# Three-pass weighings in four of five steps of each head, with low parts made on GpSimd

## What was changed

Steps 0, 1, 3 and 4 of the first 15 heads weigh in three passes over parts, except their tiles of 128 queries, which stay one fp32 product; for this the 128-wide tile of steps 0 and 4 moves to the end of the step's columns, so that the parts of `prob` are 896 wide there. The parts of v now cover all 8 key tiles. The subtractions that make the low parts of q, k, v and wq move from VectorE to GpSimd, whose queue takes them between its powers for the root mean squares. The parts of wo are kept once and not twice; they are made one head later. The exponential waits for the weighing three steps back in every case.

```diff
--- before.py
+++ after.py
@@ -31,28 +31,29 @@
 
 
 HEAD_STEPS = (
-    ((0, 0, 0, 512), (0, 3, 512, 128), (0, 1, 640, 384)),
+    ((0, 0, 0, 512), (0, 1, 512, 384), (0, 3, 896, 128)),
     ((1, 0, 0, 512), (1, 1, 512, 512)),
     ((0, 2, 0, 256), (1, 6, 256, 256)),
     ((1, 2, 0, 512), (1, 3, 512, 512)),
-    ((1, 4, 0, 512), (1, 7, 512, 128), (1, 5, 640, 384)),
+    ((1, 4, 0, 512), (1, 5, 512, 384), (1, 7, 896, 128)),
 )
 STEP_WIDTH = (1024, 1024, 512, 1024, 1024)
 
-STEP_MASKS = (((0, 1, 128), (512, 2, 128)), (), ((0, 2, 256),), (), ((0, 1, 128), (512, 2, 128)))
+STEP_MASKS = (((0, 2, 512), (896, 1, 128)), (), ((0, 2, 256),), (), ((0, 2, 512), (896, 1, 128)))
 
 STEP_ADDS = (
-    ((0, (0, 128), 0, "copy"), (0, (128, 512), 128, 640), (0, (384, 512), 512, None)),
+    ((0, (0, 128), 0, "copy"), (0, (128, 512), 128, 512), (0, (384, 512), 896, None)),
     ((1, (0, 512), 0, 512),),
     ((0, (256, 512), 0, None), (1, (256, 512), 256, None)),
     ((1, (0, 512), 0, None), (1, (0, 512), 512, None)),
-    ((1, (0, 512), 0, None), (1, (128, 512), 640, None), (1, (384, 512), 512, None)),
+    ((1, (0, 512), 0, None), (1, (128, 512), 512, None), (1, (384, 512), 896, None)),
 )
 NSTEP = len(HEAD_STEPS)
 STEPS = NSTEP * H
 
-PARTED = (3,)
-assert all(kt < HALF for i in PARTED for _, kt, _, _ in HEAD_STEPS[i])
+
+PARTED = (0, 1, 3, 4)
+PART_WIDTH = (896, 1024, 0, 1024, 896)
 
 LAST_STEP = (2, 4)
@@ -161,7 +162,7 @@
         wq_raw = sb("wq_raw", [P, DC, G * HD])
         wq_hi, wq_lo = sb("wq_hi", [P, DC, G * HD], F32R), sb("wq_lo", [P, DC, G * HD], F32R)
         wo_raw = sb("wo_raw", [P, G, D])
-        wo_hi, wo_lo = sb("wo_hi", [P, 2, G, D], F32R), sb("wo_lo", [P, 2, G, D], F32R)
+        wo_hi, wo_lo = sb("wo_hi", [P, G, D], F32R), sb("wo_lo", [P, G, D], F32R)
         gammas = sb("gammas", [P, 2])
         causal = sb("causal", [P, 2, P])
         q_square = sb("q_square", [P, T])
@@ -172,7 +173,7 @@
         k_norm = sb("k_norm", [P, KVH, T])
         v_all = sb("v_all", [P, KVH, NT, HD])
         kT_hi, kT_lo = sb("kT_hi", [P, 2, T], F32R), sb("kT_lo", [P, 2, T], F32R)
-        v_hi, v_lo = sb("v_hi", [P, 2, HALF, HD], F32R), sb("v_lo", [P, 2, HALF, HD], F32R)
+        v_hi, v_lo = sb("v_hi", [P, 2, NT, HD], F32R), sb("v_lo", [P, 2, NT, HD], F32R)
         capped = sb("capped", [P, 3, 1024])
         prob = sb("prob", [P, 3, 1024])
         prob_hi, prob_lo = sb("prob_hi", [P, 2, 1024], F32R), sb("prob_lo", [P, 2, 1024], F32R)
@@ -411,12 +412,62 @@
                                     pattern=[[0, 2], [1, P]], channel_multiplier=-1).then_inc(mask_made.sem, 1)
             nc.gpsimd.iota(expert_id[:], pattern=[[1, NE]], base=0, channel_multiplier=0,
                            allow_small_or_imprecise_dtypes=True).then_inc(expert_id_done.sem, 1)
-            for t in range(len(UNITS)):
+            def lo(out, whole, hi):
+                return nc.gpsimd.tensor_tensor(out, whole, f32(hi), ALU.subtract)
+
+            def q_lo(j, b):
+                cols = slice(b * QB, (b + 1) * QB)
+                pool.wait_ge(q_hi_done.sem, q_hi_done.at(NB * j + b))
+                lo(qT_lo[:, j % 2, cols], q_norm[:, b, :], qT_hi[:, j % 2, cols]).then_inc(q_split.sem, 1)
+
+            def k_lo(g, b):
+                cols = slice(b * QB, (b + 1) * QB)
+                pool.wait_ge(k_hi_done.sem, k_hi_done.at(NB * g + b))
+                lo(kT_lo[:, g % 2, cols], k_norm[:, g, cols], kT_hi[:, g % 2, cols]).then_inc(k_split.sem, 1)
+
+            def v_lo_part(g):
+                pool.wait_ge(v_hi_done.sem, v_hi_done.at(g))
+                lo(v_lo[:, g % 2], v_all[:, g], v_hi[:, g % 2]).then_inc(v_split.sem, 1)
+
+            def wq_lo_part(g):
+                pool.wait_ge(wq_hi_done.sem, wq_hi_done.at(g))
+                lo(wq_lo[:], wq_raw[:], wq_hi[:]).then_inc(wq_split.sem, 1)
+
+            def rinv(t):
                 pool.wait_ge(q_var_done.sem, q_var_done.at(t))
                 if t >= 1:
 
                     pool.wait_ge(q_spread.sem, q_spread.at(NB * (t - 1) + NB - 1))
                 nc.gpsimd.tensor_tensor(q_rinv[:], q_var[:], minus_half[:], ALU.pow).then_inc(q_rinv_done.sem, 1)
+
+            rinv(0)
+            rinv(1)
+            for b in range(NB):
+                k_lo(0, b)
+            rinv(2)
+            for j in range(2):
+                for b in range(NB):
+                    q_lo(j, b)
+            v_lo_part(0)
+            rinv(3)
+            rinv(4)
+            wq_lo_part(0)
+            rinv(5)
+            for h in range(H):
+                g, hg = divmod(h, G)
+                if 2 <= h + 1 < H:
+                    q_lo(h + 1, 0)
+                    q_lo(h + 1, 1)
+                if g + 1 < KVH and hg == 0:
+                    k_lo(g + 1, 0)
+                    k_lo(g + 1, 1)
+                if h + 2 < H:
+                    rinv(nth(h + 2))
+                if g + 1 < KVH and hg == 1:
+                    wq_lo_part(g + 1)
+                if g + 1 < KVH and hg == 2:
+                    v_lo_part(g + 1)
+
 
 
             for step in range(2):
@@ -474,11 +525,10 @@
                 nc.scalar.activation(kT_hi[:, g % 2, cols], k_norm[:, g, cols], ACT.Copy).then_inc(k_hi_done.sem, 1)
 
             def v_hi_part(g):
-
-                act.wait_ge(v_copied.sem, v_copied.at(1))
+                act.wait_ge(v_copied.sem, v_copied.at(NT // 2 - 1))
                 if g >= 2:
                     act.wait_ge(weighted.sem, weighted.at(NSTEP * G * (g - 1) - 1))
-                nc.scalar.activation(v_hi[:, g % 2], v_all[:, g, 0:HALF, :], ACT.Copy).then_inc(v_hi_done.sem, 1)
+                nc.scalar.activation(v_hi[:, g % 2], v_all[:, g], ACT.Copy).then_inc(v_hi_done.sem, 1)
 
             def x_hi_part(b):
                 cols = slice(b * QB, (b + 1) * QB)
@@ -497,9 +547,9 @@
 
             def wo_hi_part(g):
                 act.wait_ge(wo_in.sem, wo_in.at(g))
-                if g >= 2:
-                    act.wait_ge(out_projected.sem, out_projected.at(4 * G * (g - 1) - 1))
-                nc.scalar.activation(wo_hi[:, g % 2], wo_raw[:], ACT.Copy).then_inc(wo_hi_done.sem, 1)
+                if g >= 1:
+                    act.wait_ge(out_projected.sem, out_projected.at(4 * G * g - 1))
+                nc.scalar.activation(wo_hi[:], wo_raw[:], ACT.Copy).then_inc(wo_hi_done.sem, 1)
 
             def tanh(n):
                 w = STEP_WIDTH[n % NSTEP]
@@ -522,15 +572,12 @@
                     act.wait_ge(q_normed.sem, q_normed.at(NB * (len(FRONT) - 1) + 1))
                 if n >= 3:
                     act.wait_ge(added.sem, added.at(last_add(n - 3)))
-                    if not is_parted(n - 3):
-                        act.wait_ge(weighted.sem, weighted.at(n - 3))
-                    else:
-                        act.wait_ge(prob_split.sem, prob_split.at(parted(n - 3)))
+                    act.wait_ge(weighted.sem, weighted.at(n - 3))
                 nc.scalar.activation(prob[:, n % 3, 0:w], capped[:, n % 3, 0:w], ACT.Exp,
                                      scale=CAP).then_inc(exp_done.sem, 1)
 
             def prob_hi_part(n):
-                w, m = STEP_WIDTH[n % NSTEP], parted(n)
+                w, m = PART_WIDTH[n % NSTEP], parted(n)
                 act.wait_ge(exp_done.sem, exp_done.at(n))
                 if m >= 2:
                     user = next(u for u in range(n) if parted(u) == m - 2 and is_parted(u))
@@ -615,8 +662,8 @@
                     wq_hi_part(g + 1)
                 if g + 1 < KVH and hg == 2 and i == 2:
                     v_hi_part(g + 1)
-                if g + 1 < KVH and hg == 2 and i == 3:
-                    wo_hi_part(g + 1)
+                if g >= 1 and hg == 0 and i == 4:
+                    wo_hi_part(g)
 
 
             def normalise(k, b, to):
@@ -727,24 +774,6 @@
                 nc.vector.tensor_tensor(to, raw_of(t)[:, cols], rinv_ps(t, b),
                                         ALU.mult).then_inc(q_normed.sem, 1)
 
-            def q_lo(j, b):
-                cols = slice(b * QB, (b + 1) * QB)
-                dve.wait_ge(q_hi_done.sem, q_hi_done.at(NB * j + b))
-                lo(qT_lo[:, j % 2, cols], q_norm[:, b, :], qT_hi[:, j % 2, cols]).then_inc(q_split.sem, 1)
-
-            def k_lo(g, b):
-                cols = slice(b * QB, (b + 1) * QB)
-                dve.wait_ge(k_hi_done.sem, k_hi_done.at(NB * g + b))
-                lo(kT_lo[:, g % 2, cols], k_norm[:, g, cols], kT_hi[:, g % 2, cols]).then_inc(k_split.sem, 1)
-
-            def v_lo_part(g):
-                dve.wait_ge(v_hi_done.sem, v_hi_done.at(g))
-                lo(v_lo[:, g % 2], v_all[:, g, 0:HALF, :], v_hi[:, g % 2]).then_inc(v_split.sem, 1)
-
-            def wq_lo_part(g):
-                dve.wait_ge(wq_hi_done.sem, wq_hi_done.at(g))
-                lo(wq_lo[:], wq_raw[:], wq_hi[:]).then_inc(wq_split.sem, 1)
-
             def x_lo_part(b):
                 cols = slice(b * QB, (b + 1) * QB)
```

(35 more changed lines are left out.)

## The program it belongs to

```python
q = (x @ wq.T).reshape(b, t, H, HD).transpose(0, 2, 1, 3)      # H = 16, HD = 128, t = 1024
k = (x @ wk.T).reshape(b, t, KVH, HD).transpose(0, 2, 1, 3)    # KVH = 4
v = (x @ wv.T).reshape(b, t, KVH, HD).transpose(0, 2, 1, 3)
q = _rmsnorm(q, q_gamma)
k = _rmsnorm(k, k_gamma)
k = jnp.repeat(k, G, axis=1)                                   # G = 4
v = jnp.repeat(v, G, axis=1)
attn = jnp.einsum('bhtd,bhsd->bhts', q, k) * SCALE
attn = CAP * jnp.tanh(attn / CAP)
attn = jnp.where(causal, -jnp.inf, attn)
attn = jax.nn.softmax(attn, axis=-1)
out = jnp.einsum('bhts,bhsd->bhtd', attn, v)
out = out.transpose(0, 2, 1, 3).reshape(b, t, H * HD)
return out @ wo.T
...
x = _layernorm(x + attention)
x = _layernorm(x + mixture_of_experts(x))
```

## Where the time went without the edit

| | |
|---|---|
| time, median of 3 runs | 706.51 us (704.95 to 709.3) |
| the profiled execution's own time | 703.51 us |
| span of its trace | 701.7 us |
| TensorE (PE) busy | 672.5 us (96%) |
| VectorE (DVE) busy | 498.9 us (71%) |
| ScalarE (ACT) busy | 374.3 us (53%) |
| GpSimd (POOL) busy | 48.3 us (7%) |
| mean granted TensorE clock | 0.994 |

### One profiled run, no edit

One profiled execution on the slowest core, in us unless ns is written; L12 is line 12 of the kernel. 1 busy time (PEld: TensorE's weight loads), 2 busy tenths in 40 slices (PEclk: granted clock), 3 DMA queues, 4 the chain that ended last, 5 costly groups with the idle time before them and its releaser, 6 DMA issues.

```text
span 701.7 us, 9967 instructions
## 1 busy us (share of the span) xinstructions
PE 672.5 (96%) x3294; PEld 530.5 (76%) x3294; DVE 498.9 (71%) x1009; ACT 374.3 (53%) x467; POOL 48.3 (7%) x44
## 2 busy tenths in 40 slices
PE   5997999999999999999999989999999999999994
PEld 2545788788877888778887767788888888888873
DVE  0636688888888978889779766666666666666666
ACT  2456777666767577666676535433334433334332
POOL 0301000000000000000000013000000000000001
PEclk9999999999999999999999999999999999999998
DMA  6000001000000000000010000211111111111101
GB/s 239 0 1 32 30 1 31 1 31 1 0 31 1 31 0 1 1 1 1 2 35 1 9 1 23 61 45 45 45 49 54 46 45 45 45 52 52 45 22 61
DMA packets 18515, 21.37 MB, mean 30 GB/s; under 512 B 2480, under 2 KB 16688, under 8 KB 18480
## 3 DMA queue, kind: packets, MB, share of 16 engines
q1 hardware_dynamic: 18480, 20.92, 9.5%
HBM read 19.87 MB, written 1.05 MB: 30 GB/s over the span
## 4 chain that ended last, share of the span: by engine, by line
PE 91%; DVE 4%; issue 1%; DMA 1%; POOL 1%; ACT 1%; SPq 0%; ACTq 0%; DVEq 0%
PE psum_attn L1114 66%; PE psum_attn L1426 17%; PE psum_attn L1154 4%; PE psum_attn L1172 2%; DMA prob_sum<-in_xT 1%; POOL q_rinv L419 1%; PE psum_attn L1453 0%; DVE q_sum L710 0%; DVE prob_sum L1101 0%; DVE stats L948 0%; DVE x_lo L996 0%; ACT v_all L626 0%; DVE res L819 0%; DMA wq_raw<-in_w 0%; DVE q_square L1053 0%
## 5 line engine op out<-in xcount | busy, mean ns | idle before, releaser
L660 ACT ACTIVATE capped<-psum_attn,b 128x1024 f32<-128x1024 f32 x44 | 49.1, 1116 | 145.0 <-PE psum_attn L1114 145.0
L509 ACT ACTIVATE capped<-psum_attn 128x1024 f32<-128x1024 f32 (+1 forms) x80 | 75.2, 940 | 70.4 <-PE psum_attn L1114 70.4
L985 DVE TENSOR_TENSOR qT_lo<-prob,qT_hi 128x1024 fp32r<-128x1024 f32 x44 | 53.9, 1225 | 77.9 <-ACT qT_hi L671 77.9
L1114 PE MATMUL psum_attn<-prob,v_all 128*128 128x512 f32 (+3 forms) x324 | 108.9, 467 | 0.0
L1114 PE MATMUL psum_attn<-x_hi,wq_hi 128*128 128x512 f32 x244 | 100.5, 412 | 5.0 <-DVE x_lo L996 4.8
L1114 PE MATMUL psum_attn<-x_lo,wq_hi 128*128 128x512 f32 x244 | 96.0, 394 | 0.0
L1114 PE MATMUL psum_attn<-x_hi,wq_lo 128*128 128x512 f32 x244 | 95.7, 392 | 0.0
L529 ACT ACTIVATE prob<-capped 128x1024 f32<-128x1024 f32 (+1 forms) x80 | 77.4, 967 | 0.8 <-DVE capped L762 0.6
L1426 PE MATMUL psum_attn<-qT_hi,wq_hi 128*128 128x512 f32 x188 | 74.3, 395 | 0.6 <-DVE qT_lo L985 0.6
L1426 PE MATMUL psum_attn<-qT_lo,wq_hi 128*128 128x512 f32 x188 | 74.3, 395 | 0.0
L1426 PE MATMUL psum_attn<-qT_hi,wq_lo 128*128 128x512 f32 x188 | 74.0, 394 | 0.0
(11 more groups left out here) (144 smaller groups left out, 1178.3 us busy)
## 6 DMA issues: line engine op xcount, KB each, us to landing
wq_raw<-in_w SPq DMA_DIRECT2D x95, 128.0 KB, 2.1
wq_raw<-in_wq SPq DMA_DIRECT2D x4, 512.0 KB, 3.3
wo_raw<-in_wo SPq DMA_DIRECT2D x4, 512.0 KB, 3.2
capped<-in_wkv SPq DMA_DIRECT2D x2, 512.0 KB, 5.9
prob_sum<-in_xT SPq DMA_DIRECT2D x2, 512.0 KB, 7.1
res<-in_x SPq DMA_DIRECT2D x1, 1024.0 KB, 10.8
out_x<-v_all SPq DMA_DIRECT2D x2, 512.0 KB, 3.3
router<-in_router SPq DMA_DIRECT2D x1, 32.0 KB, 2.2
```

Source lines behind the costliest of these rows:

```text
L509: nc.scalar.activation(capped[:, n % 3, 0:w], score_ps[n % 2][:, 0:w], ACT.Tanh, scale=SCALE / CAP).then_inc(tanh_done.sem, 1)
L660: nc.scalar.activation(hidden[:, s, :], slot[s], ACT.Relu, bias=bias).then_inc(relu_done.sem, 1)
L985: nc.vector.tensor_tensor(h_lo[:, s, :], gated[:, s, :], f32(h_hi[:, s, :]), ALU.subtract).then_inc(h_split.sem, 1)
L1114: mm = nc.tensor.matmul(out, stationary, moving, start=first and j == 0, stop=final and j == len(passes) - 1, skip_group_check=True)
```

## Measured

The kernel now needs 0.81% more time.

The changed kernel takes 711.68 us (median, 710.08 to 714.81), the kernel before 705.1 us on the same chips: a ratio of 1.0081, 95% interval 1.0054 to 1.0109. It is slower by 0.8%, where 699.5 us and 693 to 708 us had been forecast. The span of the profiled execution is 712.6 us, against 701.7 us.

The account below looks back on a forecast made before the run. TensorE was taken to stay the bound, with VectorE nearly full. From 706.5 us, 12 us of TensorE savings came off and 5 us for waits and the front were added: 699.5 us, between 693 and 708.

Parts of the forecast that it names:

- What TensorE gains: Three-pass weighing in steps 0, 1 and 4 saves TensorE 0.69 us a head, 10 us in 15 heads.
- the first pass of a group: In TensorE's weighing, longer than the other passes by some 0.1 us, so the saving may be 0.9 a head, 13 us.
- the sum for VectorE and GpSimd: Per head VectorE gains 3.4 us, loses 2.2, going from 18.9 to 20.1; GpSimd needs about 1.2 us for 512 columns.
- room: GpSimd can take the low parts at about 1.2 us for 512 columns; scores use q's parts over a step later.
- The charge for waits in order: 0.3 us a head, 4 to 5 us, for low parts going ahead of other work in VectorE's fixed order.
- The beginning: At the kernel's front, 1 us lost because the first low parts take longer on GpSimd.
- The way to the slower side: VectorE's 20.1 us plus about 3 us of transposition waits sets the pace: 22.8 a head, 714 us; slower by over 1% 0.15.

## Review

### Why the prediction was wrong

**Outright:** the change is slower because the low parts of q, k, v and wq were moved to GpSimd, and GpSimd and VectorE exclude each other in SBUF. While GpSimd subtracts two tiles in SBUF (1.3 us for 512 columns), a sum, mask or copy of VectorE within SBUF that falls into that time ends only after the subtraction (a copy took 1.34 us in place of 0.22), and VectorE is the engine that the same change fills. With those low parts made on VectorE again, and the three-pass weighing kept in four of five steps, the kernel took 701.11 us, 0.9% faster than before the change; the changed kernel took 711.68 us, 0.8% slower. When GpSimd's subtractions were cut to 8 columns, at VectorE's unchanged work, the kernel took 693.58 us, 2.2% faster than before.

**What TensorE gains was right.** The forecast put it at 0.69 us a head, up to 0.9 if the first pass of a group were overcounted. With GpSimd's subtractions cut to 8 columns a head, measured over eight heads in the middle of the attention, went from 22.26 to 21.45 us, 0.81 us less.

**The failed step** was the sum for VectorE and GpSimd: three more low parts of `prob` (3.4 us a head), the others away (2.2 us), so 20.1 us of about 21.5, with GpSimd having "room" for them at 1.2 us each. VectorE's work with hardly any interference was sized well: 19.7 us a head (92.0% of 21.45, with the subtractions cut to 8 columns). The move itself was taken as free for VectorE. It cost 2.3 us a head in the changed kernel (22.0 against 19.7), all of it inside VectorE's own instructions: a mask of 256 columns 762 ns in place of 431, a copy of 128 columns 734 in place of 220. The masks alone make up about 1.0 us of it and the copy 0.5 us (an estimate: three masks and one copy a head, each by what its mean grew). Making the same parts on VectorE costs 1.9 us (21.6 against 19.7). So work was given away at a loss, and VectorE, busy for 97.4% of the time, sets the pace: a head takes 22.61 us in place of the forecast 21.8 or so (22.3 less 0.8, and 0.3 for waits).

**The charge for waits in order** (0.3 us a head) was somewhat high for VectorE's work as forecast: with that work and the subtractions cut to 8 columns a head came down by 0.81 us, which leaves at most 0.1 us for such waits beside a saving of 0.69 to 0.9. It is with all low parts on VectorE, 98.3% busy, that a head took 0.5 us more, 21.94.

**The beginning** was charged 1 us. Up to the second head it lost 4.2 us: VectorE's copy of 128 columns in that head stood at 91.4 us, against 87.2 both before and with the low parts back on VectorE. With the subtractions cut to 8 columns it stood at 85.9, so it is mostly their length that costs; whether by lengthened VectorE instructions or by low parts that come later was not tried for this stretch. Part of the distance to the kernel before may lie in the clock: from 60 to 70 us TensorE was granted 0.83 of full speed in the changed kernel and with the low parts back on VectorE, and 1.00 in the kernel before; that is a mean between its two levels of 1.2 and 2.4 GHz against the upper one. From 50 to 60 us TensorE had been busy for 8.32, 6.81 and 8.36 us of 10 in the three.

**The way to the slower side that the forecast named**, VectorE becoming the loop that sets the pace with 22.8 us a head and 714 us, came true in its end and not in its road: its reason was about 3 us of waits for transpositions on top of 20.1 us of work (which make 23.1 and not 22.8), and in the changed kernel VectorE was idle for 0.6 us a head and its work had grown to 22.0. That 22.8 lies near the measured 22.61 is luck.

**It is the exclusion and not the lateness of the low parts.** To the kernel that makes all of them on VectorE two subtractions a head were added on GpSimd, into a corner that nobody reads and nobody waits for. It went from 0.9912 to 1.0195 of the time before. With memsets of the same corner in their place it stayed at 0.9937. That VectorE is overfull by its own work alone is out as well: that work was the same in the changed kernel and in the one with 8-column subtractions, 1.0081 and 0.9784. And weighing in three passes in one step of five only, with the low parts on GpSimd, left VectorE at 18.3 us a head, hardly below the 18.8 before, though low parts of about 2 us a head had been taken from it.

The page "SBUF — State Buffer" of the Trainium skill, in its section "Who interferes with whom", says: "A DVE instruction with two SBUF inputs contends with a GpSimd instruction that reads SBUF", not with one that only writes it. It calls the contention an exclusive lock, and says that copies can contend too, in the modes that use both ports. This case agrees for two inputs: a sum of 384 columns took 1376 ns beside subtractions and 549 beside memsets, where it takes 550 alone. It agrees for the copy beside a subtraction, 1.34 us in place of 0.22. Beside memsets the copy's record grew too, from 220 to 497 ns in the mean, but the next instruction started on time, so no blocking of VectorE is seen there. By that rule each subtraction on GpSimd had to be charged with up to its whole length, 1.25 us, on VectorE. For the two of q in a head that is up to 2.5 us on top of the forecast's 20.1, so up to 22.6 us a head where the kernel before took 22.3: an estimate that points to the slower side.

The profile before held a sign of it. In the experts part GpSimd already makes three low parts of 1024 columns, and one VectorE product beside such a subtraction took 1.04 us for 256 columns, where the next of the same form took 0.42 (timeline of the kernel before):

```profile
436.99 2.40 POOL L431 TENSOR_TENSOR qT_lo<-prob,qT_hi 128x1024 fp32r<-128x1024 f32 x1 [2.56 <-ACT qT_hi L671]
438.63 1.04 DVE L1056 TENSOR_TENSOR q_raw<-q_square 128x256 f32<-128x256 f32 x1
...
440.39 0.42 DVE L1062 TENSOR_TENSOR q_raw<-q_raw 128x256 f32<-128x256 f32 x1
```

It started 1.6 us into the subtraction and ended 0.28 us after it.

### What to carry to other kernels

Before elementwise work is moved from VectorE to GpSimd, set the length of each GpSimd operation (here 1.25 us for 512 columns where nothing held it up, against 0.69 on VectorE) against what VectorE will be doing in that time: if it is an operation within SBUF, up to the whole length comes back inside VectorE's instructions. Here it was free only where VectorE had idle time to spend, as with three passes in one step of five (0.9993 of the time before), or worked from PSUM (683 ns with and without). In a profile look for the same instruction form with two durations on VectorE, and see when the next instruction starts: a lengthened instruction is counted as busy, and no wait names its cause.

### What the runs showed of the hardware

- The exclusion holds in both directions. GpSimd's power of 8 columns, which reads two tiles in SBUF, took 1.64 us in the heads of the kernel before, and 2.41 us in each of the 13 from 100 to 380 us when the low parts were back on VectorE and four steps in five weighed in three passes: it now started 0.17 to 0.18 us into a low part of `prob` on VectorE.
- VectorE operations with an input in PSUM were not lengthened: 683 ns for 512 columns beside subtractions, as without them.
- A memset on GpSimd lengthened the record of VectorE's copy within SBUF (220 to 497 ns in the mean; single copies took 0.60 to 0.64 us, ending within 0.1 us of the first memset's end), did not delay the instruction behind it, and lengthened none of the operations with two inputs.
